# Early normalisation and choice around both expert layers, and the first batch's projections ahead of the rest

### What does this kernel compute?

```python
x = x + 0.5 * ffn(layernorm(x))       # 64 experts, 8 chosen per token, and a shared one
x = x + attention(layernorm(x))       # 16 heads, 4 key/value heads, rope, causal
x = x + 0.5 * ffn(layernorm(x))       # the same weights again

# ffn, the choice
scores = sigmoid(tokens @ router_w)                       # 64 experts in 8 groups
group_scores = scores.reshape(t, 8, 8).max(-1)            # the best 4 groups stay
topk_w, topk_idx = top_k(where(expert_mask, scores, 0), 8)
# each expert takes its first 64 tokens; silu(x Wg) * (x Wu) @ Wd, weighted by topk_w
output = routed + (silu(tokens @ shared_gate_w) * (tokens @ shared_up_w)) @ shared_down_w
```

### What does the change do?

In the first layer the statistics and the normalisation go by four groups, half the tiles of each normalised by GpSimd, which also takes over two casts and a clearing. The choice goes in parts of 4, 8 and 4 tiles (8, 4 and 4 in the second layer), and the loop for far tiles is skipped as a whole where there is none. In attention's opening the first two tiles are normalised alone and go through the first batch's projections, each into a bank of its own; the other groups are normalised, transposed and copied there and in the first batch's steps. In attention's last batch the first twelve tiles are normalised, transposed and sent through the router, and the choice for them stands between the last scalings. The wait for the next scores in `scale_y` becomes an instruction of its own behind it. All four shared down projections follow the product that gives each expert's base.

```diff
 # TensorE, expert layer
-                shared_down(0)
-                shared_down(1)
-                pe.wait_ge(s_sel, 2 * n + 2)
-                pe.wait_ge(s_sc, 2 * n + 2)
+                pe.wait_ge(s_sel, 3 * n + 3)
+                pe.wait_ge(s_sc, 4 * n + 4)
                 for c in range(CH):
                     last = mm(bank[4 + c // 4][:, (c % 4) * P:(c % 4 + 1) * P],
 ...
                 mm(bank[6][:, 0:CH], before[:, :], incl[:, :, P - 1], start=True, stop=True).then_inc(s_bas, 1)
-                shared_down(2)
-                shared_down(3)
+                for g in range(4):
+                    shared_down(g)
 # TensorE, attention's opening
+                pe.wait_ge(s_first_xn, 1)
+                for t in range(TPB):
+                    last = nc.tensor.transpose(bank[4][:, t * P:(t + 1) * P], xn[:, t, :], ident)
+                last.then_inc(s_first_xt, 1)
+                pe.wait_ge(s_first_xnT, 1)
+                first_q_proj(0)
+                first_kv_proj(0)
+                first_kv_proj(1)
+                first_q_proj(1)
                 ln_transposes(1, 0)
-                kv_proj(0, 0, use(-1, "kv0"))
-                kv_proj(0, 1, use(-1, "kv1"))
-                q_proj(0, 0, use(-1, "q0"))
-                ln_transposes(1, 1)
-                ln_transposes(1, 2)
-                ln_transposes(1, 3)
-                k_transposes(0, 0, use(-1, "kT0"))
-                k_transposes(0, 1, use(-1, "kT1"))
-                q_proj(0, 1, use(-1, "q1"))
-                pe.wait_ge(s_xnT, 8)
+                k_transposes(0, 0, 0, FIRST_BANK["kT0"])
+                k_transposes(0, 1, 0, FIRST_BANK["kT1"])
 # TensorE, attention's steps
+                    if first and p < 3:
+                        if p == 2:
+                            pe.wait_ge(s_xnT, 7)
+                        ln_transposes(1, p + 1)
 ...
+                    if last and p in (5, 6, 7):
 ...
+                        if p == 7:
+                            pe.wait_ge(s_xnT, 10)
+                            router(1, 0)
+                            router(1, 1)
+                            pe.wait_ge(s_max, b * H + 14)
+                        ln_transposes(2, p - 5)
 # ScalarE, attention's end
-                attention_step(B, 0, tail=True)
-                root(2, 0)
+                copy_p(B, -2)
+                act.wait_ge(s_rt, 6)
+                score(1, 0)
+                score(1, 1)
+                copy_p(B, -1)
+                copy_inverse(B, -2)
+                score(1, 2)
                 copy_inverse(B, -1)
-                for g in range(3):
-                    copy_xnT(2, g)
+                load_table(0, ACT.Sqrt)
 # VectorE, attention's steps
-                def scale_y(b, p, next_scores=None):
+                def scores_ready(next_scores):
+
+                    wait(dve, s_qk, next_scores + 1)
+                    wait(dve, s_exp, next_scores * 2 - 1)
+                    vec.memset(scores_here[:, :], 0.0)
+
+                def scale_y(b, p):
 
                     wait(dve, s_pv, b * PAIR + (p + 1))
                     wait(dve, s_rb, b * PAIR + (p + 1))
-                    if next_scores is not None:
-                        wait(dve, s_qk, next_scores + 1)
-                        wait(dve, s_exp, next_scores * 2 - 1)
                     vec.tensor_tensor(yT[:, p % PAIR, :], bank[6][:, 0:T], inv_rows[:, p % 2, :], ALU.mult)\
                         .then_inc(s_y, 1)
 ...
                     if p >= 2 or not first:
-                        scale_y(b, p - 2, None if last and p == PAIR - 1 else P_next)
+                        scale_y(b, p - 2)
+                    if first and p < 2:
+                        normalise_group(1, range(4 * p + 8, 4 * p + 12))
+                    if last:
+                        early_normal(p)
+                    if not (last and p == PAIR - 1):
+                        scores_ready(P_next)
 # VectorE, attention's end
                 invert_sums(B, -1)
+                choose_groups(1, 0)
                 scale_y(B, -2)
-                token_scales(2, 0)
-                normalise_group(2, range(4))
+                choose_experts(1, 0)
                 scale_y(B, -1)
-                normalise_group(2, range(4, 12))
+                choose_groups(1, 1)
                 add_o(B - 1)
+                dve.wait_ge(s_oadd, B)
+                statistics(2, 1)
+                choose_experts(1, 1)
+                normalise_tokens(2, 1)
```

More of the change, by code:

```diff
@@ L320, in swap_halves @@
             def swap_halves(b, g, copied):
-                wait(sp, s_pcopy, copied)
+                if copied is None:
+                    sp.wait_ge(s_first_raw, g + 1)
+                else:
+                    wait(sp, s_pcopy, copied)
                 for h in range(4):
@@ L414, in attention_batch @@
                 widen(b, 6)
+            for g in range(4):
+                pool.wait_ge(s_rstd, g + 1)
+                for i in (4 * g + 2, 4 * g + 3):
+                    last = nc.gpsimd.tensor_scalar(xn[:, i, :], x[:, i, :], meanvar[:, i, 0:1], rstd[:, i:i + 1],
+                                                   ALU.subtract, ALU.mult)
+                last.then_inc(s_xn_pool, 1)
             pool.wait_ge(s_const, 16)
+            nc.gpsimd.tensor_copy(tri[:, :], tri_f).then_inc(s_cast, 1)
+            nc.gpsimd.tensor_copy(before[:, :], before_f).then_inc(s_cast, 1)
+            nc.gpsimd.memset(hidden[:, :, :, :], 0.0)
             for i in range(FAST):
@@ L463, in ffn @@
                             ln_transposes(ln, g + 1)
-                        router(g)
-                else:
-                    for g in range(3):
-                        router(g)
+                        router(n, g)
+                    pe.wait_ge(s_ws, 64)
+                    shared_gate_up(0)
+                else:
+                    pe.wait_ge(s_sc, 4 * n + 2)
+                    shared_gate_up(0)
                     ln_transposes(ln, 3)
[L469 to L478, removed]
+                    router(n, 3)
+                shared_gate_up(1)
                 def shared_down(g):
@@ L626, in ffn, with k_transposes @@
                 last_tile = pe.value_load(far_i[0:1, 0:1], min_val=0, max_val=TILES * P)
[L627 to L634, removed]
+                with pe.If(last_tile > 0):
+                    with pe.Fori(0, TILES // 4) as it:
+                        with pe.If(it * (4 * P) < last_tile):
+                            for u in range(4):
+                                pe.wait_ge(s_foh[n], it * 4 + (u + 1))
+                                for j in range(PAIRS):
+                                    last = mm(bank[6][:, 0:3 * C], far_onehot[:, j, :], yw[:, j, :, :],
+                                              start=(j == 0), stop=(j == PAIRS - 1))
+                                last.then_inc(s_fcmb[n], 1)
             def kv_proj(b, j, use_at):
-                wait(pe, s_xb, b + 1)
+                wait(pe, s_xb, b)
                 wait(pe, s_pcopy, use_at)
                 mm(bank[2][:, :], xb[:, j * P:(j + 1) * P], wkv[:, :], start=True, stop=True).then_inc(s_proj, 1)
-            def k_transposes(b, j, use_at):
+            def k_transposes(b, j, use_at, to=2):
                 wait(pe, s_kr, b * TPB + (j + 1))
@@ L646, in k_transposes, with first_kv_proj, first_q_proj @@
                 for gp in range(GP):
-                    last = nc.tensor.transpose(bank[2][:, gp * P:(gp + 1) * P], kd[:, j, gp * P:(gp + 1) * P], ident)
+                    last = nc.tensor.transpose(bank[to][:, gp * P:(gp + 1) * P], kd[:, j, gp * P:(gp + 1) * P], ident)
                 last.then_inc(s_proj, 1)
+            def first_kv_proj(j):
+                mm(bank[FIRST_BANK[f"kv{j}"]][:, :], xnT[:, j * P:(j + 1) * P], wkv[:, :], start=True, stop=True)\
+                    .then_inc(s_proj, 1)
+            def first_q_proj(g):
+                if g == 1:
+                    pe.wait_ge(s_done, 1)
+                for k in range(2):
+                    last = mm(bank[FIRST_BANK[f"q{g}"]][:, k * T:(k + 1) * T],
+                              wq[:, 4 * g + 2 * k:4 * g + 2 * k + 2, :].rearrange("p h d -> p (h d)"), xnT[:, 0:T],
+                              start=True, stop=True)
+                last.then_inc(s_first_q, 1)
             def q_proj(b, g, use_at):
@@ L786, in copy_xnT, with score, mark, load_table @@
                 act.wait_ge(s_xt, 4 * ln + g + 1)
-                nc.scalar.copy(xnT[:, g * 512:(g + 1) * 512], bank[LN_BANK[ln] + g][:, :]).then_inc(s_xnT, 1)
-            def ffn(n):
[L791 to L799, removed]
+                at = T if (ln, g) == (1, 0) else 0
+                nc.scalar.copy(xnT[:, g * 512 + at:(g + 1) * 512], bank[LN_BANK[ln][g]][:, at:512]).then_inc(s_xnT, 1)
+            def score(n, g):
+                act.wait_ge(s_rt, 4 * n + g + 1)
+                to, at = LOGITS_AT[n][g]
```

(127 more changed lines are left out.)

232 lines of the change are left out of this document (123 added, 109 removed).

### What does the profiler show before the change?

The page is one execution under the profiler, slowest core; times in us unless marked ns, Lnnn a source line. Parts: engine busy times, 40 slices in busy tenths (PEclk is TensorE's granted clock), DMA queues, the critical chain, the costliest instruction groups (busy, mean ns, idle before and its releaser), DMA issues.

```text
span 517.4 us, 11801 instructions
## 1 busy us (share of the span) xinstructions
PE 424.9 (82%) x3536; PEld 298.2 (58%) x3536; DVE 334.1 (65%) x1452; ACT 316.6 (61%) x1015; POOL 190.5 (37%) x250
## 2 busy tenths in 40 slices
PE   0946789956899999997999997999999774668994
PEld 0824567623467676665676664766666452456772
DVE  4788578837465565655665746566667479757883
ACT  1456354422478788786687776887888744654441
POOL 2003775004163543632533525436323100277700
PEclk9985699975599999999999999999999997558999
DMA  8951322000110101011111010110111011222202
GB/s 272 407 164 45 82 80 63 3 1 21 31 32 22 43 22 42 22 43 25 35 26 41 21 43 22 25 37 23 39 38 27 2 50 31 57 75 76 75 9 84
DMA packets 24079, 29.17 MB, mean 56 GB/s; under 512 B 7888, under 2 KB 18256, under 8 KB 23760
## 3 DMA queue, kind: packets, MB, share of 16 engines
q1 hardware_dynamic: 20800, 21.41, 14.4%
q0 software_dynamic: 3072, 6.30, 4.5%
q10 hardware_dynamic: 144, 0.76, 0.4%
HBM read 15.87 MB, written 4.19 MB: 39 GB/s over the span
## 4 chain that ended last, share of the span: by engine, by line
PE 62%; DVE 15%; ACT 7%; issue 7%; DMA 3%; POOL 3%; DVEq 1%; SPq 0%; ACTq 0%; POOLq 0%
PE bank L704 9%; PE bank L682 8%; PE bank L673 6%; PE bank L655 5%; PE bank L670 5%; PE bank L590 5%; PE bank L716 5%; PE bank L640 4%; PE bank L691 4%; POOL bufB L360 3%; DVE bufB L1262 3%; PE bank L574 2%; DMA bufB<-gather_table,token_u 2%; PE bank L548 2%; PE bank L535 2%
## 5 line engine op out<-in xcount | busy, mean ns | idle before, releaser
L360 POOL DMA_INDIRECT bufB<-gather_table,token_u x64 | 64.0, 1000 | 94.1 <-DVE token_u L1075 75.5
L893 ACT COPY bufB<-bank 128x384 f32<-128x384 f32 x128 | 61.2, 478 | 48.7 <-PE bank L682 41.1
L1262 DVE TENSOR_TENSOR bufB<-bank,bufB 128x256 f32<-128x256 f32 x64 | 27.2, 425 | 91.3 <-PE bank L673 84.0
L394 POOL TENSOR_TENSOR inv_wide<-rinv,const 128x256 f32<-128x256 f32 x64 | 52.0, 812 | 89.6 <-DVE rinv L1253 89.6
L682 PE MATMUL bank<-const,bufC 128*128 128x128 f32 x384 | 69.1, 289 | 0.3 <-ACT bufC L886 0.3
L886 ACT ACTIVATE bufC<-bufB,nmax 128x256 f32<-128x256 f32 x128 | 63.8, 498 | 0.0
L682 PEld LDWEIGHTS bank<-const,bufC 128*128 128x128 f32 x384 | 42.0, 142 | 35.9 <-issue 28.5
L884 ACT ACTIVATE bufC<-bufB,nmax 128x128 f32<-128x128 f32 x128 | 52.1, 407 | 15.3 <-DVE nmax L1272 14.5
L385 POOL TENSOR_TENSOR bufA<-bufA,const 128x512 f32<-128x512 f32 x32 | 36.1, 1127 | 58.7 <-DMA bufA<-bufA 58.7
L1272 DVE CUSTOM_DVE_ANT_0 bufB<-bank,const 128x256 f32<-128x256 f32 x128 | 53.7, 419 | 0.0
L1269 DVE CUSTOM_DVE_ANT_0 bufB<-bank,const 128x128 f32<-128x128 f32 x128 | 35.3, 276 | 10.6 <-issue 5.5
(11 more groups left out here) (146 smaller groups left out, 893.7 us busy)
## 6 DMA issues: line engine op xcount, KB each, us to landing
bufA<-bufA SPq DMA_DIRECT2D x128, 64.0 KB, 2.0
w_gu<-gate_up_dram SPq DMA_DIRECT2D x1, 4096.0 KB, 12.7
w_down<-down_dram SPq DMA_DIRECT2D x1, 2048.0 KB, 17.0
gather_table<-xn SPq DMA_DIRECT2D x2, 1024.0 KB, 10.6
x<-x_dram SPq DMA_DIRECT2D x4, 256.0 KB, 6.3
gather_table<-wdense SPq DMA_DIRECT2D x2, 512.0 KB, 4.1
bufB<-gather_table,token_u POOLq DMA_INDIRECT x64
const<-shape_constants_dram ACTq DMA_DIRECT2D x1, 747.0 KB, 5.0
```

Of the source, the lines that this page charges most:

```text
L360: nc.gpsimd.indirect_dma_start(out=rows[:, j, :], out_offset=None, in_=table, in_offset=bass.IndirectOffsetOnAxis(ap=token_u[:, j:j + 1], ...
L893: nc.scalar.copy(pT[:, h % 4, :], bank[4 + h % 2][:, 0:3 * P]).then_inc(s_pt, 1)
```

### What were the times without the change?

| what | value |
|---|---|
| time, median of 3 runs | 519.52 us (519.32 to 522.71) |
| the profiled execution's own time | 519.51 us |
| its span | 517.4 us |
| busy: TensorE, VectorE, ScalarE, GpSimd | 424.9, 334.1, 316.6, 190.5 us |
| chain that ended last | PE 62%, DVE 15%, ACT 7%, issue 7%, DMA 3%, POOL 3% |
| mean granted TensorE clock | 0.906 of full speed |

### What was predicted before the run?

Attention was taken as bound by TensorE, its steps by one hand-over, the output scaling waiting for the next scores. Gains of 6 (steps), 7 (opening) and 3 (expert layers) sum to 16 us, giving 503.5 us, range 496 to 511.

### Faster or slower?

Change in run time: -3.1%.

| kernel | median, us | the kernel before beside it, us | ratio, 95% interval |
|---|---|---|---|
| changed | 504.18 (503.86 to 505.58) | 519.72 | 0.9694 (0.9654 to 0.9735) |

The changed kernel is 15.5 us faster. Its profiled execution took 504.02 us with a span of 502.1 us; TensorE is busy for 419.1 us, VectorE for 341.2, ScalarE for 315.5, GpSimd for 195.9, and the mean granted clock is 0.906 as before.

The account below looks back on a forecast made before the run.

Parts of the forecast that it names:

- attention's steps: Attention's steps: moving the wait for the scores behind the output scaling frees 6 of the 10.3 us inverse rows lose.
- The opening: Attention's opening, from the add to the first scores: first scores about 10 us earlier, a gain of 7 us.
- the giving back: Attention's first steps: transposes, copies and normalisations moved there take back 3 us of the earlier first scores.
- The first expert layer: First expert layer: choice ends 4 us earlier, most lost to four shared down projections; a gain of 1.5 us.
- The second expert layer: Second expert layer: choice ends 4 us earlier, projections and a delayed last add take most; a gain of 1.5 us.
- The rival: Attention and expert layers: another wait, the opening's lead lost, projections outweighing the choice; stays at 519 us; 0.06 within 1%.

### Why was the prediction near the time, and which of its terms were wrong?

The prediction gave 503.5 us, range 496 to 511, as the sum of 6 us in attention's steps, 7 in attention's opening and 1.5 in each expert layer. Measured were 504.18 us against 519.72. That the total was met so closely is luck, because two wrong terms nearly cancel: the steps were worth about twice what was counted, and the second layer lost time where a gain was counted.

**The main cause: the order of one wait in attention's steps.** The prediction named the mechanism: scaling the output waited for the next scores, though its own inputs were ready earlier, and TensorE's inverse rows waited for the scaling. It counted 6 of the 10.3 us that the inverse rows had lost, as the steps at attention's ends have other waits. With this order alone changed (and a memset of one number to carry the wait), the kernel took 506.12 us instead of 518.57, 12.4 us less; with it alone put back in the changed kernel, 518.06 us. The step that failed is the size: the named wait was taken as the most that could be won, and the ends were marked down. With only the wait moved, a batch of eight steps in the middle of attention became 2.10 us shorter (34.17 to 32.07), of which TensorE's idle time is 1.29; the remaining 0.81 us had no wait beside them and lay within the busy time that the profile models for the same 248 matmuls. Every second one of the middle batches gained only 1.2 to 1.5 us. The ends did not gain less: the first batch became 3.41 us shorter (41.93 to 38.52), in part at a higher granted clock (0.91 against 0.87), and the last stretch, up to attention's last scores, 2.98. What bounds the step was right: after the change TensorE is busy for 31.99 of the 32.07 us.

**The opening.** The prediction had the first scores come 10 us earlier, with 3 us given back in the first steps. They came 9.5 us earlier (132.96 to 123.42). In time, the opening and the first layer together are worth 6.7 us on top of the moved wait (506.12 to 499.40, with the early choice of the second layer left out), of which the first layer is some 0.4 at most, by the add that ends it. In the profiled executions 1.9 us of the whole lie behind the second layer's first token lists, where the change's other parts stay (71.98 to 70.07 us to the end); no run took these apart. The opening's own lead was 7.0 us at the key and value product made in the second batch and 5.6 at attention's last scores. So the term of 7 us held, or nearly, and so did the giving back, 2.1 to 4.1 us where 3 was counted: from the first scores to that product it takes 38.52 us with the moved wait alone, 40.63 in the changed kernel and 42.65 in it without the early choice; the granted clock in these stretches is 0.91, 0.94 and 0.85.

**The first expert layer.** The prediction had the choice end 4 us earlier, most of it lost to four shared down projections behind the product that gives each expert's base, and still counted 1.5 us. The base product ran only 2.07 us earlier (39.02 to 36.95), and all of that was lost: the 32 matmuls of the projections behind it took 5.13 us, at a granted clock of 0.50 (1.2 GHz, the lower of the two levels), and the first slot product, the next on the way to the token lists, started at 42.13 instead of 42.16. With the projections spread between the eight slot products the first started at 39.81, but the kernel took 503.52 us against 503.29 for the changed kernel beside it: the projections then delayed the later slot products.

**The second expert layer.** The prediction counted a gain of 1.5 us, and its early choice cost about 4: with the normalisation, transposes, router and choice of the first twelve tiles put back behind attention the kernel took 499.40 us, against 504.18 and 503.29 for the changed kernel. With the wait ahead of the scaling in both, it was 514.55 against 518.06. The prediction foresaw that the last add would come later, and it did: its statistics follow the last scores after 20.43 us instead of 15.62. The base product, at the choice's end, followed them 1.6 us earlier, where 4 had been counted. The step that failed is to have weighed only the choice and the last scalings, at attention's end. The cost lies in the steps before: from the seventh batch's key and value product to the last scores it takes 58.77 us with the early part and 51.71 without, while the stretch behind it, to the second layer's first slot product, gains 0.6 us (2.2 in the pair with the wait ahead). In the first of these stretches, ScalarE loads a table twice among the exponentials, and TensorE's transposes for the layer norm wait 1.99 us for VectorE ahead of attention's own products; the granted clock then falls to a mean of 0.64 over 378 to 387 us (0.50 from 382 to 386), where it is 1.00 without. TensorE's idle time in the stretch is 3.49 us more and its busy time 3.57 more, with 407 matmuls instead of 400. Leaving out the root and so both loads shortened the stretch by 2.2 us (to 55.71, from 57.91 in the run beside it), all of it idle time, and the kernel to 500.90 us, from 503.29, with intervals that overlap. Of the other 4.0 us, 1.24 are idle and 2.76 busy time; how the latter divide between the clock and the added transposes was not taken apart.

The price of a table load is a point where a page and this trace can be compared. The Trainium skill, page "ScalarE: Activation LUTs", section "What ACT_TABLE_LOAD costs", gives about 1283 ns for the load and about 2.66 us with the drain for each switch to another set. The trace agrees with the load, 1.28 us, but shows no such drain here: the read-out of the last exponential before it ended at 375.34 us, the load ran from 375.36 to 376.64, and its root began at 376.65.

**The rival.** The prediction's way to no gain had three parts: another wait in the scaling's place, the opening's lead given back, the projections outweighing the choice. The first did not come: with the wait moved, TensorE is idle for under 0.1 us in three of the five middle batches, and for 1.6 and 3.1 in the two others. The second came for 2 to 4 of 9.5 us. The third came in full in both layers: the first slot product starts 0.03 us earlier in the first, and in the second 0.2 later behind attention's last scores than before.

### What carries over to other kernels?

Where an engine waits for several events before an operation, ask of each whether that operation needs it: a wait that belongs to the next operation, put one place too early, was worth 12.4 us here, the most of any part. An idle time with a releaser beside it shows that a chain is tight; it need not be the most that can be won from it, as 10.3 us of it stood against 12.4 won here. Work that is moved under a busy stage must fit every engine there, tables and order of queues too: twelve tiles' normalisation and choice, moved under attention's last batch, cost 7.1 us there and gave back 0.6.

### What did the runs show of the hardware?

An instruction of 0.06 us on VectorE, a memset of one number between the scores and the scaling, went with 0.38 us more for a batch of eight steps (34.17 to 34.55), in steps that otherwise do the same, and with 0.85 and 1.09 more for the two that lead from one turn of a loop to the next; behind the scaling, where it stands in the changed kernel, a batch of the first kind takes 32.08 us with it.

In attention's opening, VectorE took longer beside GpSimd: normalising four tiles takes 1.11 us at 380.86, but in the changed kernel's opening it took 3.32 us, while GpSimd worked:

```profile
118.78 3.32 DVE L1094 TENSOR_SCALAR xn<-x,meanvar,rstd 128x128 f32<-128x128 f32 x4
119.20 0.72 POOL L396 TENSOR_TENSOR bufB<-bufC 128x256 f32<-128x256 f32 x1
119.89 2.13 POOL L402 TENSOR_TENSOR bufA<-bufA,const 128x512 f32<-128x512 f32 x2
...
122.03 0.74 DVE L1400 COPY bufC<-bank 128x256 f32<-128x256 f32 x2
```

The 2.2 us more are about the length of GpSimd's two multiplications (2.13), and the key copies, which the first scores need, stand behind. The Trainium skill, page "SBUF — State Buffer", section "Who interferes with whom", says that the two engines share a pair of ports, and that a `tensor_scalar` of VectorE may need it, one then waiting for the other's whole instruction. The trace agrees with that in its 3.32 us; no run here did the one without the other.
